# Products that nobody reads, put where TensorE waits

**Profile.** One profiled execution on the slowest core, in us unless ns is written; L12 is line 12 of the kernel. 1 busy time (PEld: TensorE's weight loads), 2 busy tenths in 40 slices (PEclk: granted clock), 3 DMA queues, 4 the chain that ended last, 5 costly groups with the idle time before them and its releaser, 6 DMA issues. The chain is left out here.

```text
span 1416.1 us, 39130 instructions; the slowest of 8 cores (1402.4 to 1416.1 us)
## 1 busy us (share of the span) xinstructions
PE 1187.0 (84%) x15647; PEld 817.4 (58%) x15647; DVE 974.5 (69%) x2047; ACT 785.6 (55%) x1297; POOL 505.5 (36%) x420
## 2 busy tenths in 40 slices
PE   5999999994849998888575789889888899789984
PEld 3566666663526775566343456656666666566663
DVE  2888888884357426666344778878888878878862
ACT  2788888883314333355322456667666666567662
POOL 0000000002100004000104787677776877767740
PEclk7899999997768999799677899999999999999996
DMA  5400000001300000000200223333333333333220
GB/s 166 115 19 19 20 19 19 20 12 44 92 3 1 1 0 1 1 3 3 89 14 1 64 79 92 88 80 88 84 98 81 84 93 82 98 78 83 55 65 12
DMA packets 70805, 73.17 MB, mean 52 GB/s; under 512 B 25867, under 2 KB 44577, under 8 KB 70370
## 3 DMA queue, kind: packets, MB, share of 16 engines
q1 hardware_dynamic: 70626, 70.68, 19.1%
HBM read 34.39 MB, written 2.95 MB: 26 GB/s over the span
## 5 line engine op out<-in xcount | busy, mean ns | idle before, releaser
L3092 POOL TENSOR_TENSOR loc_rot<-loc_rot,loc_part 128x512 f32<-128x512 f32 x120 | 153.6, 1281 | 149.2 <-DVE loc_part L2804 148.2
L2623 PE MATMUL loc_p_w<-local_wqkv,loc_sT 128*128 128x512 f32 x360 | 194.1, 631 | 6.7 <-DVE loc_part L2804 3.0
L634 DVE CUSTOM_DVE_ANT_0 att_biased<-att_p_s,time_bias 128x1024 f32<-128x1024 f32 x128 | 156.3, 1222 | 43.5 <-ACT att_probs L684 28.3
L3100 POOL TENSOR_TENSOR loc_rnorm<-loc_floor,minus_half 128x16 f32<-128x16 f32 x60 | 173.5, 2904 | 0.2
L684 ACT ACTIVATE att_probs<-att_biased,att_least 128x1024 f32<-128x1024 f32 x128 | 147.5, 1152 | 46.9 <-DVE att_least L634 43.0
L575 PE MATMUL att_p_t<-ident,att_probs 128*128 128x128 f32 x1024 | 142.5, 277 | 6.8 <-DVE att_pT L642 5.5
L575 PEld LDWEIGHTS att_p_t<-ident,att_probs 128*128 128x128 f32 x1024 | 118.2, 142 | 43.2 <-issue 15.8
L2802 DVE TENSOR_TENSOR loc_rot<-loc_p_w,local_table 128x512 f32<-128x512 f32 x120 | 82.3, 686 | 87.9 <-ACT loc_square L2963 79.1
L2963 ACT ACTIVATE loc_square<-loc_p_w 128x512 f32<-128x512 f32 x120 | 69.3, 607 | 83.8 <-PE loc_p_w L2623 83.6
L721 POOL COPY att_v<-v_all 128x64 f32<-128x64 f32 x16 | 3.8, 237 | 271.9 <-PE att_p_o L587 271.9
L642 DVE COPY att_pT<-att_p_t 128x512 f32<-128x512 f32 x128 | 87.8, 686 | 2.9 <-PE att_p_t L575 2.9
(11 more groups left out here) (426 smaller groups left out, 2545.7 us busy)
## 6 DMA issues: line engine op xcount, KB each, us to landing
loc_vw<-loc_v SPq DMA_DIRECT2D x478, 64.0 KB, 2.0
local_wqkv<-in_L_ffn_Wqkv SPq DMA_DIRECT2D x36, 256.0 KB, 3.7
local_wo<-in_L_ffn_Wo SPq DMA_DIRECT2D x6, 512.0 KB, 4.8
q_pair<-q_terms SPq DMA_DIRECT2D x48, 48.0 KB
k_pair<-k_terms SPq DMA_DIRECT2D x48, 48.0 KB
local_w<-in_L_ffn_W1p SPq DMA_DIRECT2D x6, 384.0 KB, 3.0
prj_xT<-in_L_attn_xT SPq DMA_DIRECT2D x2, 1024.0 KB, 9.2
expert_w<-in_L_ffn_w SPq DMA_DIRECT2D x1, 2048.0 KB, 11.2
```

The lines of the kernel that those rows point to most:

```text
L634: dve.tensor_tensor_reduce(biased[:, t % 2, :], p_s[t % 2][:], g.time_bias[:, TB - 1 - t:TB - 1 - t + SEQ], 1.0, -NEG, ALU.add, ALU.min, l ...
L2623: pe.matmul(p_w[n % 2][:], sT[:, step % 2, 0:P], ly.wqkv[:, side(step), m * CH:(m + 1) * CH], start=True, stop=True)\
L3092: pool.tensor_tensor(rot[:, m], rot[:, m], part[:, m], ALU.add).then_inc(s_add, 1)
L3100: pool.tensor_tensor(rnorm[:, half], floor_[:, half], g.minus_half[:, 0:LOCAL_HEADS], ALU.pow).then_inc(s_pow, 1)
```

**Timings so far.**

| what | value |
|---|---|
| time, median of 3 runs | 1417.79 us (1415.28 to 1421.01) |
| time of the profiled execution | 1417.92 us |
| its span, slowest of 8 cores | 1416.1 us (cores: 1402.4 to 1416.1) |
| mean granted clock of the cores | 0.914 to 0.934 |
| PE busy | 1187.0 us, 84% |
| PE weight loads busy | 817.4 us, 58% |
| DVE busy | 974.5 us, 69% |
| ACT busy | 785.6 us, 55% |
| POOL busy | 505.5 us, 36% |

**Task.**

```python
x = layernorm(x + biased_attention(x))        # 16 heads, full softmax with a time bias
x = layernorm(x + binary_ffn(x))              # gelu(x @ bw1.T + b1) @ bw2.T + b2
x = layernorm(x + linear_attention(x))        # elu(.)+1 features
x = layernorm(x + expert_ffn(x))              # 8 experts, each takes its top tokens
x = layernorm(x + multilevel_attention(x))    # window of 64 and 4 pooled levels
x = layernorm(x + lilora(x))                  # W plus up_aux @ up @ down @ down_aux
x = layernorm(x + hedgehog_attention(x))      # chunked linear attention
x = layernorm(x + local_transformer(x))       # 6 layers, window 32, gated ffn
```

**Patch.** A helper, `keep_clock`, issues n bf16 products of 128 x 128 by 128 x 512 on a tile of ones into a PSUM bank that is written before it is read again. It is called at 13 places; one memset for the new tile of ones is added to the first stage. Nothing else is changed.

```diff
--- before.py
+++ after.py
@@ -154,6 +154,12 @@
                 ph.clear_before(sp)
 
 
+def keep_clock(pe, g, bank, n):
+
+    for _ in range(n):
+        pe.matmul(bank[:, 0:CH], g.ones16[:, 0:P], g.ones16[:], start=True, stop=True)
+
+
 def across(ap, n):
 
     return ap.unsqueeze(2).to_broadcast([ap.shape[0], ap.shape[1], n])
@@ -235,6 +241,7 @@
             if transposed:
                 @block.tensor
                 def _(pe):
+                    keep_clock(pe, g, turned[LAST], 8)
                     for n in range(GROUPS):
                         for j in range(*SPANS[n]):
                             if n < LAST:
@@ -318,6 +325,7 @@
             @block.gpsimd
             def _(pool):
                 pool.memset(g.minus_half[:], -0.5).then_inc(s_set, 1)
+                pool.memset(g.ones16[:], 1.0)
                 pool.memset(g.ones[:], 1.0).then_inc(s_set, 1)
 
 
@@ -919,11 +927,13 @@
 
             @block.tensor
             def _(pe):
+                keep_clock(pe, g, hid[3], 14)
                 pe.wait_ge(s_bin, 2)
                 for n in range(2):
                     for j in range(HT):
                         mm = pe.transpose(hid[n][:, j * P:(j + 1) * P], w[:, n, j * P:(j + 1) * P], g.ident[:])
                 mm.then_inc(s_turn, 1)
+                keep_clock(pe, g, hid[2], 3)
                 pe.wait_ge(s_wT, 2)
 
                 def up(c, first=False):
@@ -947,6 +957,8 @@
                 down(0)
                 down(1)
                 for n in range(3):
+                    if n:
+                        keep_clock(pe, g, hid[3], 4)
                     norm.turn(pe, n)
 
 
@@ -1041,6 +1053,7 @@
                                 mm.then_inc(s_y, 1)
                         mm.then_inc(s_y, 1)
                 for n in range(3):
+                    keep_clock(pe, g, p_den, 5)
                     norm.turn(pe, n)
 
             @block.scalar
@@ -1160,10 +1173,13 @@
             def _(pe):
                 pe.wait_ge(s_in, 96)
                 pe.matmul(p_w[0][0:RANK, :], down_T[:], down_aux[:], start=True, stop=True).then_inc(s_p, 1)
+                keep_clock(pe, g, p_y[0], 3)
                 pe.wait_ge(s_w, 1)
                 pe.matmul(p_w[1][0:UP, :], up_T[:], inner[:], start=True, stop=True).then_inc(s_p, 1)
+                keep_clock(pe, g, p_y[0], 3)
                 pe.wait_ge(s_w, 2)
                 pe.matmul(p_w[2][:], outer[:], up_auxT[:], start=True, stop=True).then_inc(s_p, 1)
+                keep_clock(pe, g, p_y[0], 3)
                 pe.wait_ge(s_w, 3)
                 for it in range(NCH // 2):
                     for s in range(2):
@@ -1316,8 +1332,9 @@
                         rank()
                     if (c, e) == (1, 4):
                         norm.turn(pe, 0)
-                norm.turn(pe, 1)
-                norm.turn(pe, 2)
+                for n in (1, 2):
+                    keep_clock(pe, g, hid[3], 4)
+                    norm.turn(pe, n)
 
             @block.gpsimd
             def _(pool):
@@ -1743,6 +1760,7 @@
                 pe.wait_ge(s_xe, 1)
                 for chunk in range(EARLY):
                     pooled_keys(None, "K", chunk)
+                keep_clock(pe, g, p_s[0], 12)
                 pe.wait_ge(s_set, 6)
                 pe.wait_ge(s_const, CONST)
                 extras(None, "E", 0, 0, 1)
@@ -1751,14 +1769,15 @@
                 cleaned(None, "K", EARLY - 1)
                 cleaned(None, "E", 0)
                 near_scores(0, 0)
+                keep_clock(pe, g, p_e, 6)
                 far_scores(0, 0)
                 for chunk in range(EARLY, len(CHUNKS)):
                     pooled_keys(None, "K", chunk)
                 sequences(pe, seq)
                 mix(0, TB - 1)
-                turn_back(TB - 1)
-                turn_context(TB - 1)
-                out_project(TB - 1)
+                for last in (turn_back, turn_context, out_project):
+                    keep_clock(pe, g, p_s[0], 3)
+                    last(TB - 1)
 
             @block.scalar
             def _(act):
@@ -2722,6 +2741,7 @@
                     mm.then_inc(s_full[1], 1)
 
                 def prologue():
+                    keep_clock(pe, g, p_o[0], 8)
                     shifted(0)
                     shifted(1)
                     for n in range(HALVES):
@@ -3188,6 +3208,7 @@
         g.ident = sb("ident", [P, P])
         g.ones = sb("ones", [P, P])
         g.minus_half = sb("minus_half", [P, 32])
+        g.ones16 = ctx.enter_context(nc.sbuf_tensor("ones16", [P, CH], BF16))
         set_constants(nc, g)
         with ExitStack() as early:
             g.early = load_early(nc, early, dram)
```

**Effect.** The edit cost 0.91% of the run time.

Over five executions of each, the kernel before took 1420.12 us (1415.28 to 1422.45) and the changed one 1429.74 us (1428.09 to 1437.33): a ratio of 1.0091, 95% interval 1.0069 to 1.0114. The change makes the kernel slower by 0.9%. The profiled execution took 1428.84 us, with a span of 1427.1 us on its slowest core (core 7 again) and 1413.2 to 1427.1 us over the cores. The mean granted clock of the cores rose, from 0.914 to 0.934 before to 0.930 to 0.943.

What follows compares the result with a forecast made beforehand. PE was taken to lose time at lower clock in short stages' openings, the local transformer (45%) keeping its inner order. Terms -2.8 - 1.5 - 1 - 1.8 - 0.5 + 0 + 1.5 + 0.3 = -5.8 us; forecast 1411.5 us, range 1403 to 1419.

Steps and rivals of the forecast that it cites:

- The change acts only on the short stages between the long ones: Short stages, where PE waits for DVE, ACT or a transfer and its first products run at lower clock; sum -5.8 us.
- the way to the other side: Clock doesn't rise in most places, products only delay ready work in three places: 1423 us; no chance of its own.
- Binary ffn: PE is the limit once weights are there; 16 passes at full clock take 6.9 us, not 9.10: 2.8 us gained.
- Hedgehog's opening: Start of hedgehog attention, 4.5 us of work at half clock: 1.5 us gained.
- Lilora: Nothing won: DVE then waits 4.73 us more for the stage's end, which SyncE's issuing sets.
- Linear attention's opening: Start of linear attention: 1 us gained.
- Its tail with the 15 products and the experts' opening: Linear attention's end: products cost about 2 us, return as much; clock may fall again in 3.63 us idle: 0.
- Multilevel attention's opening: Some 12 us at half clock, held up for part: 2.5 us, less 0.7 us ahead of last norm group.
- Multilevel attention's tail: End of multilevel attention: 0.5 us gained.
- Local transformer: Its start: eight products at half clock, estimated 3.4 us, stand before PE's first transpose: 1.5 us lost.
- The memset: Setting the new tile of ones in the first stage: costs 0.3 us.

**Why the prediction was wrong.**

The forecast was 1411.5 us, a gain of about 6 us; the kernel took 1429.74 us, 9.6 us more than before. Of the gains in the sum two came, the binary ffn's and hedgehog attention's, and three did not. What overturned the forecast was not in the sum.

**The main cause of the slowdown is the place of the block borders in PE's instruction stream.** The change adds 74 products, 148 PE instructions, ahead of multilevel attention's steps. PE's program arrives in blocks of 256 instructions, and each step of that stage has a run of 256 instructions (the mix products, probabilities by values) which PE issues in 1.8 us. Moved by 148, the borders fell so that one block was almost this run alone, and PE stopped for up to 2.1 us, waiting for no semaphore, in up to five of the steps and again at the stage's end: its waits in the mix products that no semaphore explains went from 2.6 to 11.0 us on core 0, and from its second step to its end the stage lost 13.4 us (mean of eight cores). The stops of over 0.45 us alone sum to 8.0 to 10.4 us per core, 9.5 us on average, and each stands at a border. The other 3.9 us of the stage are not separated; the clock may be a part of them: it fell to 0.50 for 3.4 to 17.1 us of the six steps on every core, always behind the core's first stop, where it had stayed at 1.00. With the borders left or put back, on all eight cores of three kernels (the one before, the one with 256 instructions of tiny products, the whole change with 108), it stayed at 1.00 through the steps.

With 148 instructions of tiny products alone added to the kernel before, none of the change's products among them, the kernel took 1.0118 times as long (1.0058 to 1.0177) and these waits were 12.3 us; with 256 such instructions, a whole block, 1.0014 (0.9993 to 1.0035) and 2.6 us; with 108 more added to the whole change, so that its borders lie as before, the ratio fell from 1.0091 to 1.0013 (0.9969 to 1.0057) and the waits were 2.6 us again.

The step of the prediction that failed is the first: "The change acts only on the short stages between the long ones". It was taken for granted that instructions of 0.2 to 0.4 us each in idle time cost nothing elsewhere. They stand in the same stream as everything behind them. The sum had no term for it, and the way to the other side that was named (a clock that doesn't rise, 1423 us) was another mechanism. At the second step of multilevel attention, a long stage, the changed kernel was 2.1 us ahead of the kernel before, and at that stage's end 11.3 us behind it.

The terms, one by one, measured by how much earlier or later the same VectorE instructions start in the trace of the changed kernel than in that of the kernel before, mean of eight cores:

- Binary ffn, forecast 2.8 us: 3.7 us came. Its 16 f32 passes took 7.13 us, against 9.10 before and 6.9 forecast, at a granted clock of 1.00 instead of 0.50. The mechanism was right, and the gain 0.9 us larger.
- Hedgehog's opening, forecast 1.5 us: 1.3 us. Right.
- Lilora, forecast nothing, because SyncE's issuing of transfers ends the stage: 0.2 us. VectorE's wait at the stage's end was 3.94 us instead of 4.73. Right.
- Linear attention's opening, forecast 1 us: 0.0 on average, with single cores from -2 to +1.5 us. Why nothing came is open. Its tail with the 15 products and the experts' opening, forecast 0: 0.8 us lost. The experts still began at a clock of 0.51, after 3.67 us of idle time that nothing fills.
- Multilevel attention's opening, forecast 1.8 us net: 0.0. The products held the clock at 1.00 between 572 and 576 us, where it had been 0.50, and PE was done earlier. But it then waited 4.08 us for ScalarE's eviction of q where it had waited 2.11 us: VectorE and ScalarE set the first step's end. A gain that was off the path.
- Multilevel attention's tail, forecast 0.5 us: 0.6 us lost, with one more stop of PE in its last mix products. With the borders put back 1.2 us came (mean of six cores).
- Local transformer, forecast 1.5 us lost: 2.4 us lost. The eight products took 3.57 us in front of a transpose that was ready, and on most cores the clock had not risen behind them: on core 7 the first four projection passes took 3.56 us, as before (3.47 us), so nothing was paid back. With the borders put back and these eight products left out, the first rotation comes 0.2 us earlier than before instead of 2.1 us later.
- The memset, 0.3 us: the first norm comes 0.6 us later on average, with cores between -1.5 and +2.8 us; not separable.

Without the memset and the tail with its stop these terms (the experts' end +0.2 among them) sum to -3.7 + 0.8 + 0.2 + 0.0 - 0.2 - 1.3 + 2.4 = -1.8 us, against -5.8 us forecast: the two openings that gained on the path are partly paid for by the local transformer's start. What the change would bring with its borders in place is not settled by that. With 54 tiny products to put them back, the last norm came 3.1 us earlier than in the kernel before (mean of six cores, from 2.2 us later to 6.3 us earlier), though these products themselves cost 1.6 us, while the ratio of the times, 1.0013 with an interval from 0.9969 to 1.0057, allows anything from 4 us gained to 8 us lost.

On the blocks the Trainium skill, page "Runtime: NRT & Kernel Launch", section "Instruction fetch mechanics", says that instruction memory is refilled in blocks of 16 KiB, 256 instructions, and that crossing a border is "mostly hidden". The first half agrees with this case (packets of 16.4 KB, stops 512 instructions apart). The second agrees for most borders (in the kernel before, core 0 has 125 packets and 17 stops of over 0.45 us) and not for those inside the mix products, where a block was used up in 1.8 us: up to 2.1 us were in the open.

**What to carry to other kernels.**

Instructions in an engine's idle time are free in time but not in place: they move every block border behind them. After any change to the number of PE instructions, look at the waits for "issue" in the densest runs of small products of all later stages before the change itself is judged, and test a suspicion with a pad of cheap instructions that completes 256: if the time comes back, it was the border. The place of the pad is to be checked too: in the binary ffn's wait of 6.2 us 74 tiny products cost nothing, in the output projection 54 cost 1.6 us. In this kernel, products that hold the clock paid where PE's next work was on the path and the wait was long enough for them; where PE had ready work, as at the local transformer's first instruction, they cost more than they gave on every core.

**What the runs showed of the hardware that was not expected.**

- A stop of PE at a block border lasts up to 2.1 us when the 256 instructions of the block are issued in 1.8 us. A packet of the instruction queue had landed 1.4 to 1.5 us before PE went on (594.28 and 595.68 us in one stop, and alike in five on core 0).
- The stops are no feature of the change: the local transformer has them in the kernel before as well. Idle times of PE of over 0.45 us with no semaphore to wait for sum to 25.0 to 29.0 us per core there, the longest 2.7 us, and all 131 of the eight cores stand at a border of 256. In the changed kernel they sum to 24.7 to 32.4 us in that part. That is over two and a half times what the change cost; whether it lies on the path is not shown, and no run tried to win it back.
- Eight bf16 products of 512 columns ahead of the local transformer lift the clock on some cores and not on others. In the changed kernel they did on cores 1 and 6, where the four passes behind them took 1.89 us and the first rotation came 1.2 us later; on cores 0, 2, 3, 4, 5 and 7 these passes took 3.56 to 3.62 us and the rotation came 2.7 to 3.0 us later. With the borders put back it was cores 0, 4 and 7 that had 1.89 us. Fourteen products (5.66 us), with eight in the norm ahead of them, lifted it in the binary ffn.
